# DVE's additions of gathered rows moved from the up phases into the down phases of the end stage

**Trace summary.** The page is one execution under the profiler, slowest core; times in us unless marked ns, Lnnn a source line. Parts: engine busy times, 40 slices in busy tenths (PEclk is TensorE's granted clock), DMA queues, the critical chain, the costliest instruction groups (busy, mean ns, idle before and its releaser), DMA issues. The chain is left out here.

```text
span 1091.7 us, 24219 instructions
## 1 busy us (share of the span) xinstructions
PE 1030.6 (94%) x8364; PEld 958.2 (88%) x8365; DVE 620.3 (57%) x1610; ACT 509.6 (47%) x1129; POOL 422.1 (39%) x535
## 2 busy tenths in 40 slices
PE   5995999999999999999999899999999999999798
PEld 5994888888888888888888798999999999999798
DVE  3665666766777676777766755433333444354364
ACT  3552445444544544454444463545444455544252
POOL 2001232344342533425242330606660656164882
PEclk9996999999999999999999599999999999999899
DMA  9616999800000100001011243322333413313553
GB/s 190 127 41 217 356 345 345 281 19 24 22 23 28 28 28 15 13 29 27 28 26 61 79 137 127 111 94 94 110 113 117 134 58 134 120 44 92 137 153 99
DMA packets 104628, 115.32 MB, mean 106 GB/s; under 512 B 29856, under 2 KB 94848, under 8 KB 104576
## 3 DMA queue, kind: packets, MB, share of 16 engines
q1 hardware_dynamic: 75936, 73.82, 22.1%
q0 software_dynamic: 18176, 29.12, 9.3%
q10 hardware_dynamic: 10464, 11.70, 3.2%
HBM read 51.53 MB, written 62.95 MB: 105 GB/s over the span
## 5 line engine op out<-in xcount | busy, mean ns | idle before, releaser
L1296 POOL TENSOR_TENSOR prob<-prob,rc 93x372 f32<-93x372 f32 x128 | 103.2, 806 | 308.1 <-DVE rc L1175 307.6
L1851 DVE TENSOR_TENSOR act_s<-up_ps,act_s 128x384 fp32r<-128x384 f32 (+1 forms) x168 | 81.7, 492 | 177.1 <-ACT up_ps L1698 175.9
L908 PE MATMUL pj_ps<-xg,wA 128*128 128x372 f32 x768 | 152.7, 346 | 5.5 <-DVE split L744 3.6
L1696 ACT ACTIVATE act_s<-up_ps 128x384 fp32r<-128x384 f32 (+1 forms) x168 | 73.8, 439 | 149.3 <-PE up_ps L1589 144.8
L908 PEld LDWEIGHTS pj_ps<-xg,wA 128*128 128x128 f32 x768 | 129.4, 190 | 14.5 <-DVE split L744 4.7
L1069 ACT ACTIVATE probT<-t_ps 93x372 f32<-93x372 f32 x128 | 60.7, 474 | 93.0 <-PE t_ps L929 92.5
L894 PE MATMUL pj_ps<-wB,xg 128*93 128x512 f32 x384 | 102.7, 403 | 0.8 <-ACT h_s L666 0.8
L1179 DVE TENSOR_TENSOR oT<-o_ps,oT 128x372 fp32r<-128x372 f32 x64 | 34.8, 543 | 106.0 <-ACT oT L1074 106.0
L1589 PE MATMUL up_ps<-rx,wB 128*128 128x256 f32 (+1 forms) x576 | 86.4, 308 | 0.6 <-issue 0.6
L1603 PE MATMUL dn_ps<-wB,act_s 128*128 128x256 f32 x720 | 85.5, 279 | 0.0
L1589 PEld LDWEIGHTS up_ps<-rx,wB 128*128 128x128 f32 x576 | 83.5, 188 | 1.6 <-issue 0.8
(11 more groups left out here) (201 smaller groups left out, 1969.4 us busy)
## 6 DMA issues: line engine op xcount, KB each, us to landing
slots<-zeros SPq DMA_DIRECT2D x8, 3072.0 KB, 23.7
y_rows<-zeros SPq DMA_DIRECT2D x5, 2688.0 KB, 20.0
rows_in<-slots SPq DMA_DIRECT2D x22, 384.0 KB, 3.5
y_rows<-rows_out ACTq DMA_DIRECT2D x22, 384.0 KB, 2.5
raw<-in_L_ffn_routed_up POOLq DMA_DIRECT2D x7, 1024.0 KB, 5.5
raw<-in_L_ffn_routed_down POOLq DMA_DIRECT2D x7, 1024.0 KB, 8.1
ln_out<-split SPq DMA_DIRECT2D x8, 744.0 KB, 3.2
frames<-in_x SPq DMA_DIRECT2D x8, 400.0 KB
```

What stands on the lines that cost most here:

```text
L908: ins = pe.matmul(pj_ps[:, t, 0:N], wA[:, wp, at:at + P], xg[:, dp, m, :], start=(k == 0), stop=(k == 5))
L1296: pool.tensor_tensor(p, p, rc[:, u % 2, :].unsqueeze(2).broadcast_to([TP, 4, SL]), ALU.mult).then_inc(scaled, 1)
L1696: act.activation(act_s[:, HI, f, 0:width], up_ps[:, f % 4, 0:width], ACT.Gelu).then_inc(ract_hi, 1)
L1851: dve.tensor_tensor(act_s[:, LO, f, 0:width], up_ps[:, f % 4, 0:width], act_s[:, HI, f, 0:width], ALU.subtract).then_inc(ract_lo, 1)
```

**Starting point.**

| what | value |
|---|---|
| median of 3 runs | 1092.68 us (1092.55 to 1094.3) |
| the profiled execution, its own time | 1093.34 us |
| its span in the trace | 1091.7 us, mean granted clock 0.977 |
| PE busy | 1030.6 us (94%) |
| DVE busy | 620.3 us (57%) |
| ACT busy | 509.6 us (47%) |
| POOL busy | 422.1 us (39%) |
| first gather issued | 995.26 us |
| last add begins | 1088.91 us |

**Computes.**

```python
def _expert(x, w_up, w_down):
    h = gelu(x @ w_up, approximate=False)          # 256 -> 1024
    return h @ w_down                              # 1024 -> 256

probs = softmax(x @ router_w)                      # x: normalised h, 32 x 93 rows of 256
top_k_prob, top_k_idx = top_k(probs, 2)
gates = einsum('bsk,bske->bse', top_k_prob, one_hot(top_k_idx, 8))
routed = sum over e of gates[..., e:e+1] * _expert(x, routed_up[e], routed_down[e])
h = h + _expert(x, shared_up[0], shared_down[0]) + routed
```

**Patch.** Two waits, of the last group's adds and stores, name their own chunk's combine instead of all 24 or a whole group's. The combines of the end stage take other places in DVE's order: before, one after each of the splits 2 to 6 of groups 4 to 6 and 2 to 7 of group 7 and one ahead of each add of group 3; after, none among the splits of groups 3 to 6, three among those of group 7, and the others ahead of, between and behind the adds.

```diff
--- before.py
+++ after.py
@@ -1493,7 +1493,7 @@
                 out_rows = out.rearrange("b s n -> (b s) n")
 
                 def store_out(g, chunks=range(C)):
-                    sp.wait_ge(combined, (g + 1) * C)
+                    sp.wait_ge(combined, g * C + chunks[-1] + 1)
                     sp.wait_ge(summed, g * C + chunks[-1] + 1)
                     to = out_rows[g * N:(g + 1) * N, :].rearrange("(c p) n -> p c n", p=R)[:, chunks[0]:chunks[-1] + 1, :]
                     at = h_rows(g, chunks[0] * HD, (chunks[-1] + 1) * HD).rearrange("p (c n) -> p c n", n=HD)
@@ -1726,7 +1726,7 @@
                 def add(g, c):
                     dve.wait_ge(dn_done, g * C + (c + 1))
                     if g == LN:
-                        dve.wait_ge(combined, NC)
+                        dve.wait_ge(combined, LN * C + c + 1)
                     dve.tensor_tensor(h_chunk(g, c), h_chunk(g, c), dn_chunk(c), ALU.add).then_inc(summed, 1)
 
                 def combine(b):
@@ -1871,16 +1871,21 @@
                 find_places()
                 put_y(expert(E - 1))
 
-                chunks = {G1: (), G1 + 1: range(3, 8), G1 + 2: range(8, 13), G1 + 3: range(13, 18), G1 + 4: range(18, NC)}
+                between = {G1: ((0,), (), (1,), ()), G1 + 1: ((2, 3), (4, 5), (6,), (7,)),
+                           G1 + 2: ((8, 9), (10,), (11,), (12,)), G1 + 3: ((13, 14), (15,), (16,), (17,)),
+                           G1 + 4: ((21,), (22,), (23,), ())}
+                during = {G1 + 4: {2: 18, 4: 19, 6: 20}}
                 for g in range(G1, NG):
                     for f in range(FC):
                         split(g, f)
-                        for b in chunks[g][f - 2:f - 1] if f >= 2 else ():
+                        if f in during.get(g, {}):
+                            combine(during[g][f])
+                    for c in range(C):
+                        for b in between[g][c]:
                             combine(b)
-                    for c in range(C):
-                        if g == G1:
-                            combine(c)
                         add(g, c)
+                    for b in between[g][C]:
+                        combine(b)
 
 
 # ---- launch: one core; inputs and outputs as the reference has them ----
```

**Estimate beforehand.** The prediction took POOL's gathers to set the new end: PE gains about 12.8 us (10.5 in group 4, 0.75 in each of groups 5 to 7), of which 10.7 reach the end, giving 1082.0 us, between 1080.5 and 1084.5.

**Effect.** The edit saved 1.0% of the run time.

The kernel after takes 1081.27 us, the median of 4 runs (1080.4 to 1082.04), beside 1092.62 us (1092.22 to 1094.3) for the kernel before on the same chip: 11.35 us less, a ratio of 0.9895 with a 95% interval of 0.9884 to 0.9907. The profiled execution took 1080.4 us, and its span is 1078.8 us. On the page of the profile PE is busy for 1022.5 us (95%), DVE for 621.7, ACT for 509.1 and POOL for 420.8, beside 1030.6, 620.3, 509.6 and 422.1 before: nearly the same work in a shorter span. PE's busy time fell from 88.8 to 83.6 us in the end stage, whose matmuls now run at the full clock and without a break; the other 3 us lie ahead of what was changed.

A forecast was written before the change was run, and what follows sets the result against it.

The forecast's parts named there:

- 10.5 us for group 4: Group 4's down phase: PE gains 10.5 us, its 72 matmuls ending near 1025 instead of 1035.39, some 2.7 us of it slower clock.
- the pace it names: Group 4's down phase: the first 15 matmuls ran at about 0.135 us each; all 72 at this pace end near 1025.
- 0.75 us from each group: Groups 5, 6 and 7: a short wait of PE for the last split goes, gaining 0.75 us in each.
- 12.8: PE in the end stage: total gain of about 12.8 us, from group 4 and groups 5 to 7, not all reaching the end.
- the gathers would set the new end: End of the kernel: last chunk there at 1077.2, PE done near 1076, so gathers set the end; 10.7 us gained.
- foretold to end at 1078.6 us: Last add: last chunk at 1077.2, then combine (1.0 us) and add (0.42 us), ending about 1078.6 instead of 1089.33.
- 4.3 had been taken as usual: Last gather: data arrives 4.3 us after its issue ends at 1072.87, so the last chunk is there at 1077.2.
- 10.7: End of the kernel: 10.7 us gained, the last add ending about 1078.6 instead of 1089.33.
- The feared way to slower: Down phases: combines waiting for gathers hold each group's first add and PE's third chunk, with clock drops: about 1095 us; slower 0.02.

**Why the prediction was right.**

**The main cause.** In the kernel before, TensorE's down phase waits for splits (DVE's subtractions, which give the low half of the activated values) that stand in DVE's queue behind combines (DVE's additions of gathered rows), and these wait for GpSimd's gathers. Group 4 met them too early. ACT had finished the group's last part by 1016.89 us, but the last two splits ran at 1023.49 and 1025.80, behind combines. Timeline of the kernel before:

```profile
1016.42 0.47 ACT L1657 ACTIVATE up_ps<-up_ps 128x372 f32<-128x372 f32 x1
...
1023.49 0.54 DVE L1723 TENSOR_TENSOR act_s<-up_ps,act_s 128x372 fp32r<-128x372 f32 x1
...
1025.80 0.54 DVE L1723 TENSOR_TENSOR act_s<-up_ps,act_s 128x372 fp32r<-128x372 f32 x1
```

From the start of group 4's down phase to the start of the next group it took 19.52 us; after the change it took 8.52, 11.0 us less. With half of the gathers left out (the rows of the second routed expert) and DVE's order and work kept, the last 101 us of the kernel before became 9.6 us shorter (8.0 by the medians), and TensorE's waits for splits fell from 9.3 us to 3.0. The 11.0 us are 7.03 us of waiting, 2.71 us of a slower clock behind it (51 matmuls took 9.00 us against 6.29), and the rest, 1.26 us, of stopping and starting three times and of the slow clock between the waits (three matmuls took 1.00 us there at half the clock, three others 0.62 at the full one). The prediction had 10.5 us for group 4, where the pace it names, 0.135 us a matmul, gives 10.0; undisturbed, the 72 matmuls took 8.68 us, 0.12 each.

The clock is seen in windows of PE alone in the kernel before; the columns are us, busy us, granted clock, DMA share, GB/s:

```profile
1015.71:1017.74 2.03, 2.03 (x16) 1.00 0.43 83
1017.74:1024.09 6.35, 0.62 (x4) 0.85 0.84 255
1024.09:1026.39 2.30, 1.00 (x3) 0.50 0.31 88
1026.39:1029.00 2.61, 2.61 (x12) 0.50 0.37 72
1029.00:1031.50 2.50, 2.50 (x14) 0.50 0.35 91
1031.50:1035.10 3.60, 3.60 (x28) 0.87 0.34 82
```

PE was busy for 0.62 of 6.35 us, the clock fell from 2.4 to 1.2 GHz, and it stayed there through 5 us of unbroken work. The Trainium skill, page "TensorE: Matmul & The Clock Gate", section "What's actually happening", names these two levels, the lower one after idleness; this trace agrees.

**The short waits.** In groups 5 to 7 the last split came 0.75 us after PE wanted it, since DVE needed 1.37 us for each split with a combine where ACT gives a part each 1.02 us. The prediction took 0.75 us from each group, 2.25 us in all, though three combines stay among the splits of group 7. The groups, group 7 with them, gave 1.14 to 1.16 us each, 3.45 in all: an interrupted down phase also costs a stop and a start (its 21 and 51 matmuls are busy for 9.10 us, an uninterrupted 72 for 8.68). So the mechanism was right and this term was too small by 0.4 us a group; with group 4's, PE's gain was 14.5 us where the prediction had 12.8. With half of the gathers left out of both kernels, so that none came late to PE, the new order was 4.8 us shorter over four groups, 1.2 each.

**What didn't reach the end.** PE's last matmul ended 14.5 us earlier (counted from the start of group 3's up phase), but the last add only 12.3. The prediction said that the gathers would set the new end, and they do: their issues come every 1.59 us, and the last combine waited for its rows until 1074.88 us, 1.05 us after the last matmul. With half the gathers left out of the kernel after, the last add ended 0.45 us behind the last matmul in place of 2.58, and the end stage was 2.1 us shorter.

**The sizes.** The last add was foretold to end at 1078.6 us and ended at 1076.41. Of these 2.2 us, 0.7 is that the first gather was issued earlier (994.56 against 995.26), 0.7 that the 48 gathers took 75.65 us and not 76.32 to be issued, and 0.9 that the last one landed 3.4 us after its issue ended, where 4.3 had been taken as usual; 0.1 us between the last combine and add goes the other way. The 4.3 was no usual case: the median of the kernel before is 4.7 us from the start of a gather's issue, so 3.4 after its end. The two spans lie 12.9 us apart where the prediction had 10.7. That the total, 1082.0 us, came closer to the measured 1081.27 is in part luck: the four runs are spread over 1.6 us and the profiled one was the shortest.

**The feared way to slower.** Late gathers might have held the first add of a group, and through it PE's third chunk. After the change DVE did wait for gathers, 11.2 us in all, but each group's later combines stand behind its first add, and no wait is long enough to reach PE. The danger is real, though: with the last three combines all put ahead of the last group's first add, and the old broad waits with them, PE waited 5.63 us there and the end stage was 5.1 us longer. So the narrow wait of the adds, with the last additions in between, carries 5.1 of the 12.3 us, and the order in the up and down phases the other 7.2. The stores' wait has no part in the 5.1: in that kernel the span ended 2.3 us after the last add, as it did with the change (2.4). With the stores' wait alone put back it ended 3.5 us after, 1.1 us more in one trace, which the timed runs don't show (1080.95 us).

**Not a matter of one group.** With only groups 3 and 4 in the new order, the wait moved to group 5 (7.5 us, clock loss behind it) and only 1.8 us of the end stage were gained. With only groups 5 to 7 in the new order, 4.5 us were gained. Together it is 12.3 us, more than the sum of the two. By the medians the gains are 2.5, 3.2 and 11.35 us, which says the same.

**What to carry to other kernels.**

DVE ran its instructions in the order of the program: a split that was ready stood behind a combine that waited 3.15 us for its rows. So an instruction that waits for a late DMA must not stand ahead of one that feeds the busiest engine; put it where that engine's next work is already released, here behind the last split of a group. Such a wait in one group also gives the transfers time for the next: if it is taken out of one place alone, it comes back one group later, so the whole schedule has to be held against the transfers' pace. And when the busy engine has been freed, count what the transfers alone need up to their last one: that floor ate 2.1 of PE's 14.5 us.

**What the runs showed of the hardware.**

The loss behind a wait of PE is not the same each time. After 7.03 us of waits in group 4 of the kernel before, the next 51 matmuls took 9.00 us. With groups 5 to 7 alone in the new order they took 7.34 us in group 4, behind 7.4 us of waits; with groups 3 and 4 alone in the new order they took 7.47 us in group 5, behind 7.5 us. Behind a wait of 0.75 us they take 6.3. Why the clock came back at different times stays open. In the kernel after with the old waits of adds and stores put back, 5.63 us without work were followed by about 3 us at half the clock and the return to full speed after them. Windows of PE alone in that kernel, columns as above:

```profile
1065.90:1071.70 5.80, 5.79 (x49) 1.00 0.57 141
1071.70:1077.33 5.63, 0.01 (x1) 0.67 0.17 51
1077.33:1079.00 1.67, 1.67 (x8) 0.50 0.27 76
1079.00:1080.50 1.50, 1.50 (x9) 0.53 0.29 85
1080.50:1081.80 1.30, 1.30 (x11) 1.00 0.00 0
```

A gather of 124 rows of 1 KB took a median of 4.7 us from the start of its issue to its landing (4.0 to 8.0 in the kernel before, 4.0 to 7.7 after). Of this GpSimd was busy for 1.29 us, and it issued one every 1.6 us. The Trainium skill, page "DMA: Bandwidth & Descriptors", section "Anatomy of one DMA — SWDGE (gpsimd) path", gives a fixed part of about 2.0 us for a DMA of this path and a part for the bytes. By that section's fit, 127 KB would take 2.3 us, an estimate. These gathers took twice as long, and the measurement decides.
